# Gated attention and feed-forward: the small transposes put on VectorE in 32x32 blocks, and TensorE's step put in another order

## The chip, the cores and the metric

The kernel runs on one core of one Trainium2 chip. A core has five engines with queues of their own: TensorE (PE in the rows, and PEld for its loading of weights), VectorE (DVE), ScalarE (ACT), GpSimd (POOL) and SyncE (SP), which issues most of the transfers here. Sixteen DMA engines move data. The metric is the time of one execution in microseconds (us) on the device; lower is better.

## The reference, cut to what matters

Everything is fp32. Attention has 32 query heads in 8 groups; the four heads of a group share one 64-wide slice of the context, which is both key and value. Then comes a feed-forward with one pair of matrices for each of 16 blocks of 128 permuted columns.

```python
x = x + jnp.tanh(g_xattn[0]) * attention(_layernorm(x), ctx, ctx, mask)
x = x + jnp.tanh(g_ffn[0]) * ffn(_layernorm(x), up, down, perm)
# x (16, 224, 2048), ctx (16, 750, 512), mask (224, 750), up (16, 128, 512), down (16, 512, 128)
scores = jnp.einsum('bsgrd,btgd->bgrst', xq, xk) / math.sqrt(64) + mask
probs = softmax(scores)
out = jnp.einsum('bgrst,btgd->bsgrd', probs, xv)
# ffn: gather columns by perm, @up, gelu, @down, scatter back
```

## The kernel before, in words

The program has three stages, one after another: `attention`, `feed_forward`, `transpose_back`. The change is in the first, and at the seams to the others.

Attention works in **pairs**: one of 16 batches and two of the 8 groups, 64 pairs in all, four to a batch; u is the pair's number and n = u & 3. A pair has 7 **steps** (j = 0 to 6; m counts them through). Partition p of a step's 128 rows holds head r = p // 32 and one of 32 queries, so that 7 steps make 224 queries by 4 heads. A step has three parts on TensorE:

- **scores** (L386): for each of the two groups (gg), 128 rows by 750 keys. Queries and keys are each cut into a high and a low part of type fp32r (`q_hi`, `q_lo`, `k_hi`, `k_lo`), and three products are added, 12 matmuls in all. They need 64 partitions of channels, so queries and keys must stand transposed, channels on partitions.
- **transposes of the probabilities** (`turn_probs`, L398): 2 groups by 6 slices of 125 keys, three slices to a PSUM bank.
- **value product** (`weigh`, L417): steps 0 to 3 of a pair are one chunk (512 columns), steps 4 to 6 another (384 columns); each chunk's 6 slices of keys are spread over three later steps, two at a time.

Between them, VectorE adds the mask and takes the row minimum of the negated scores (`mask_and_max`, L648), ScalarE takes the exponentials and their sums (L524), and both copy the turned probabilities out of PSUM: ScalarE three banks of a step (L534), VectorE one (L659). The order on each engine is written out by hand in its `period(u, n)`. On TensorE a step is: turn group 0 of the last step, scores, a piece of the value product, turn group 1 of the last step.

Four other things are transposed for each pair, all of them on TensorE in full 128x128 blocks against the identity, into the bank `m_ps` or `o_ps`: the keys (`turn_keys`, L343, 6), the normalized queries (`turn_queries`, L353, 7), the attention's result back to rows (`turn_back`, L361, 7), and the new x of the pair (`turn_x1`, L370, 7), which is stored transposed in DRAM. Each needs copies out of PSUM by ScalarE and VectorE (`keys_out`, `keys_low`, `queries_out`, `queries_low`, `att_evacuate`, `normalize`, `x1t_out`), and the waits on `m_ps` chain them through the steps. GpSimd normalizes the next pair's x (L293, L299) and adds x to the result (L311). VectorE takes the statistics of the next batch's x (`take_stats`, L619) in the seven steps of the pair with n = 2, for which the batch's x is fetched in the pair with n = 1 (`load_x`, L212, SP's queue), after that pair's keys and values.

`feed_forward` gathers rows of the stored x1, works on 448 columns at a time, and reads the mean and deviation of each column from DRAM. `transpose_back` turns 28 tiles of 128 rows and stores each to the output.

## Time and profile before

| | us |
|---|---|
| median of 3 runs | 3448.75 (3432.43 to 3456.43) |
| the profiled execution, its own time | 3461.16 |
| its span | 3459.1 |
| first mask step begins | 36.2 |
| last mask step begins | 2450.4 |
| last stage, from about | 3300 |

By busy time TensorE leads with 2965.8 us (86% of the span), then VectorE with 2252.5 us (65%), ScalarE with 2090.9 us (60%) and GpSimd with 924.8 us (27%). These are averages over three stages with different limits: attention takes about 2470 us, the feed-forward about 820 us, the last stage about 160 us. A row of a group of instructions reads: line, engine, operation, what is written from what, shapes, count, then busy time, mean duration of one in ns, and the idle time of the engine just before such instructions with what ended it. A matmul's end is modelled, so what a dense run of matmuls costs is read from the start of one row to the start of the next.

### The profile page before, as it was taken

The numbers are of one execution on the slowest core, as the hardware profiler recorded it, in microseconds if no ns is written. First come the engines' busy times: TensorE is split into PE (matmuls) and PEld (weight loads), VectorE is DVE, ScalarE is ACT, GpSimd is POOL, SyncE is SP. The second block draws the span as 40 slices with busy tenths as digits, with TensorE's granted clock in tenths as the row PEclk, the third lists the DMA queues.
The fourth block names the chain that finished last, engine by engine and source line by source line (L and its number), as shares of the span: only waits on it lengthen the run. The fifth ranks groups of instructions, "written<-read, shape, count | busy, mean of one in ns | idle before, by whom it ended". The sixth has DMA issues, their size and how long they took to land. (4 is left out here: it accounts for less than half of the span.)

```text
span 3459.1 us, 62965 instructions
## 1 busy us (share of the span) xinstructions
PE 2965.8 (86%) x19140; PEld 2106.3 (61%) x19140; DVE 2252.5 (65%) x4099; ACT 2090.9 (60%) x4127; POOL 924.8 (27%) x664
## 2 busy tenths in 40 slices
PE   5998999899899989989999998999588888888754
PEld 3665656555565666556555555566377777777644
DVE  3666666566566656665666656666379899999611
ACT  3666666666666666666666666667355665555411
POOL 1111111211111121111111111111276667776300
PEclk9999999999999999999999999999789999999966
DMA  4221312132121213222131212211232222221199
GB/s 80 52 54 31 57 38 51 30 63 50 34 53 42 51 30 57 46 44 51 36 60 31 54 46 47 51 37 32 66 109 76 91 76 97 97 97 64 68 349 326
DMA packets 330820, 244.31 MB, mean 71 GB/s; under 512 B 124272, under 2 KB 320624, under 8 KB 322672
## 3 DMA queue, kind: packets, MB, share of 16 engines
q1 hardware_dynamic: 321840, 152.04, 20.6%
q0 software_dynamic: 4608, 58.72, 4.3%
q10 hardware_dynamic: 4032, 29.36, 2.1%
q8 instruction: 171, 2.80, 0.4%
q14 instruction: 169, 1.38, 0.1%
HBM read 151.99 MB, written 88.11 MB: 69 GB/s over the span
## 5 line engine op out<-in xcount | busy, mean ns | idle before, releaser
L524 ACT ACTIVATE probs<-neg_scores,neg_max 128x750 f32<-128x750 f32 x896 | 824.9, 921 | 759.0 <-DVE neg_max L648 759.0
L398 PEld LDWEIGHTS pt_ps<-ident,probs 128*125 128x125 f32 x5376 | 663.8, 189 | 595.7 <-issue 397.3
L398 PE MATMUL pt_ps<-ident,probs 128*125 128x128 f32 x5376 | 824.6, 290 | 215.4 <-ACT probs_t L534 153.1
L648 DVE CUSTOM_DVE_ANT_0 neg_scores<-s_ps,mask_sb 128x750 f32<-128x750 f32 x896 | 805.1, 936 | 125.5 <-PE s_ps L386 89.1
L417 PE MATMUL o_ps<-probs_t,values 125*64 125x512 f32 (+1 forms) x3072 | 681.5, 561 | 4.3 <-issue 3.7
L659 DVE COPY probs_t<-pt_ps 125x384 f32<-125x384 f32 x448 | 249.8, 558 | 660.9 <-PE pt_ps L398 660.9
L534 ACT ACTIVATE probs_t<-pt_ps 125x384 f32<-125x384 f32 x1344 | 609.8, 487 | 61.7 <-PE pt_ps L398 50.9
L311 POOL TENSOR_TENSOR x_pair<-att_n,x_raw 128x512 f32<-128x512 f32 (+1 forms) x128 | 146.4, 1144 | 1719.2 <-DVE att_n L674 1719.2
L1031 DVE TENSOR_TENSOR hid_lo<-hid,hid_hi 128x896 fp32r<-128x896 f32 x256 | 417.6, 1671 | 46.2 <-ACT hid_hi L1012 45.1
L1006 ACT ACTIVATE hid<-up_ps 128x896 f32<-128x896 f32 x256 | 235.3, 919 | 334.4 <-PE up_ps L971 288.1
L417 PEld LDWEIGHTS o_ps<-probs_t,values 125*64 125x64 f32 x3072 | 191.9, 139 | 289.7 <-issue 288.8
L386 PE MATMUL s_ps<-k_hi,q_hi 64*128 64x512 f32 (+1 forms) x1792 | 281.7, 393 | 1.4 <-DVE q_lo L640 1.4
L980 PE MATMUL dn_ps<-hid_hi,w_hi 128*128 128x448 f32 x512 | 197.4, 386 | 92.8 <-DVE xg L1036 92.5
L386 PE MATMUL s_ps<-k_lo,q_hi 64*128 64x512 f32 (+1 forms) x1792 | 235.0, 340 | 0.0
L386 PE MATMUL s_ps<-k_hi,q_lo 64*128 64x512 f32 (+1 forms) x1792 | 234.1, 339 | 0.0
L1012 ACT ACTIVATE hid_hi<-hid 128x896 fp32r<-128x896 f32 x256 | 228.3, 943 | 0.0
L969 PE MATMUL up_ps<-x_hi,w_hi 128*128 128x448 f32 x512 | 192.5, 376 | 33.8 <-DVE x_lo L1024 33.8
L908 POOL TENSOR_TENSOR xnorm<-centered,rstd_w 128x448 f32<-128x448 f32 x128 | 193.5, 1512 | 93.2 <-DVE x_lo L1024 72.9
L902 POOL TENSOR_TENSOR centered<-xg,mean_w 128x448 f32<-128x448 f32 x128 | 183.9, 1437 | 36.0 <-DMA xg<-x1t_scratch,rows_of 12.9
L970 PE MATMUL up_ps<-x_lo,w_hi 128*128 128x448 f32 x512 | 191.3, 374 | 0.0
L971 PE MATMUL up_ps<-x_hi,w_lo 128*128 128x448 f32 x512 | 191.0, 373 | 0.0
L982 PE MATMUL dn_ps<-hid_hi,w_lo 128*128 128x448 f32 x512 | 190.5, 372 | 0.0
(77 smaller groups left out, 3672.7 us busy)
## 6 DMA issues: line engine op xcount, KB each, us to landing
x_raw<-in_x_dram SPq DMA_DIRECT2D x64, 448.0 KB, 9.8
x1t_scratch<-x1t_sb SPq DMA_DIRECT2D x128, 224.0 KB, 3.2
z_in<-zt_scratch SPq DMA_DIRECT2D x28, 1024.0 KB, 16.3
out_dram<-z_out ACTq DMA_DIRECT2D x28, 1024.0 KB, 7.8
keys<-in_ctx_dram SPq DMA_DIRECT2D x64, 375.0 KB
values<-in_ctx_dram SPq DMA_DIRECT2D x64, 375.0 KB
w_raw<-in_L_ffn_up_dram SPq DMA_DIRECT2D x16, 256.0 KB, 2.7
w_raw<-in_L_ffn_down_dram SPq DMA_DIRECT2D x16, 256.0 KB, 3.1
```

What stands on the lines that cost most here:

```text
L386: last = pe.matmul(s_ps[gg][:, c0:c1], q[slot][rows, at], key[slot][rows, c0:c1], start=(k == 0), stop=(k == 2))
L398: last = pe.transpose(pt_ps[half][0:TT, k * P:(k + 1) * P], probs[gg][:, t * TT:(t + 1) * TT], ident[:, :])
L417: last = pe.matmul(o_ps[rows, 0:width], values[slot][:, t, rows], probs_t[c][gg][:, :, t, :], start=(t == 0), stop=(t == NT - 1))
L524: act.activation(probs[gg][:, :], neg_scores[gg][:, :], ACT.Exp, bias=neg_max[:, s:s + 1], scale=-1.0, accum_out=row_sum[:, s // (2 * NJ), ...
L534: act.activation(probs_t[c][gg][:, j - c * CH[0], half * HALF:(half + 1) * HALF, :], pt_ps[half][0:TT, 0:HALF * P], ACT.Copy).then_inc(pt_ ...
L648: dve.tensor_tensor_reduce(out=neg_scores[gg][:, :], in0=s_ps[gg][:, 0:T], in1=mask_sb[:, j, :], scale=-1.0, scalar=3.0e38, op0=ALU.add, o ...
L659: dve.tensor_copy(probs_t[c][gg][:, j - c * CH[0], HALF:NT, :], pt_ps[1][0:TT, 0:HALF * P].rearrange("p (t c) -> p t c", c=P)).then_inc(pt ...
L908: pool.tensor_tensor(xnorm[par][:, :], centered[:, :], rstd_w[:, cols(c)], ALU.mult).then_inc(x_normed, 1)
L980: pe.matmul(dn_ps[:, 0:COLS], w_hi[hh][:, w], hid_hi[par][:, m, :], start=(m == 0), stop=False)
L1006: act.activation(hid[par][:, at, :], up_ps[half][:, :, 0:COLS], ACT.Gelu).then_inc(gelu_done, 1)
L1012: act.activation(hid_hi[par][:, at, :], hid[par][:, at, :], ACT.Copy).then_inc(hid_hi_done, 1)
L1031: dve.tensor_tensor(hid_lo[par][:, at, :], hid[par][:, at, :], hid_hi[par][:, at, :].bitcast(F32), ALU.subtract).then_inc(hid_lo_done, 1)
```

## The change

The layout of channels is quartered: a partition block of 32 now holds 32 channels or 32 rows, so that turning every 32x32 block by itself is all the turning that keys, queries, result and x1 need. VectorE does these turns (`transpose`, which works on 32x32 blocks), TensorE only those of the probabilities. x and keys are therefore fetched in runs of 32 floats (128 bytes) where runs of 64 and 128 floats stood; x in 16 transfers of a batch for 4, keys in 8 of a pair for 1. The cut into high and low parts, and the division by the sums, are GpSimd's now; the sums of a row sit on other partitions than the result does, and 16 small transfers from SBUF to SBUF bring them there for each pair (`spread_sums`). TensorE's step is scores, all 12 transposes of the last step's probabilities, value product; the bank `m_ps` is a third bank for turned probabilities. The second chunk's value product is spread over four steps (1, 2, 2 and 1 slices). Rows of x1 stand in another order, so the columns' means are stored in runs of 4 bytes for 28, and each output tile in 4 transfers of 32 rows.

```diff
-    x_view = x.rearrange("b (p j) (g r d) -> b r p j g d", j=NJ, g=NG, r=NR)
-    ctx_view = ctx_in.rearrange("b (t p) (n c) -> b n p t c", p=TT, n=NPAIR)
+    x_view = x.rearrange("b (p j) (n gg r dh i) -> b n gg dh p j r i", j=NJ, n=NPAIR, gg=2, r=NR, dh=2)
+    keys_view = ctx_in.rearrange("b t (n a i) -> b n a t i", n=NPAIR, a=NR)
+    values_view = ctx_in.rearrange("b (t p) (n c) -> b n p t c", p=TT, n=NPAIR)
...
-        pt_ps = [ps(f"pt_ps{i}", 512) for i in range(2)]
+        pt_ps = [ps(f"pt_ps{i}", 512) for i in range(3)]
         o_ps = ps("o_ps", 512)
-        m_ps = ps("m_ps", 512)
-        sums_ps = m_ps[:, CH[1] * P:CH[1] * P + NJ]
+        sums_ps = pt_ps[1][:, HALF * P:HALF * P + NJ]
...
+                for n in range(NPAIR):
+                    for gg in range(2):
+                        for dh in range(2):
+                            at = DH * gg + PJ * dh
+                            dst = x_raw[at:at + PJ, par, n].rearrange("p j (r i) -> p j r i", r=NR)
+                            sp.dma_start(dst, x_view[b, n, gg, dh]).then_inc(x_arrived, 16)
...
+                whole = T // PJ
+                for a in range(NR):
+                    rows = slice(PJ * a, PJ * (a + 1))
+                    src = keys_view[batch_of(u), n & 3, a]
+                    sp.dma_start(keys[slot][rows, 0:whole, :],
+                                 src[0:whole * PJ, :].rearrange("(c q) i -> q c i", q=PJ)).then_inc(keys_in[slot], 16)
+                    sp.dma_start(keys[slot][PJ * a:PJ * a + T - whole * PJ, whole, :],
+                                 src[whole * PJ:T, :]).then_inc(keys_in[slot], 16)
...
+            def spread_sums(u, slot):
+
+                sp.wait_ge(expd, (u + 1) * (2 * NJ))
                 sp.sem_inc(sp_passed, 1)
-                sp.wait_ge(xt_dve, u + 1)
+                await_(sp, inverted, u)
                 sp.sem_inc(sp_passed, 1)
                 for gg in range(2):
-                    sp.dma_start(x1t_view[u & 3, gg][:, :, bass.ds(batch_of(u) * SQ, SQ)],
-                                 x1t_sb[DH * gg:DH * (gg + 1)].rearrange("p r q j -> p r (q j)")
+                    for dh in range(2):
+                        at = DH * gg + PJ * dh
+                        for r in range(NR):
+                            sp.dma_start(sums[at:at + PJ, r, :],
+                                         row_sum[PJ * r:PJ * (r + 1), slot, gg, :]).then_inc(sums_in, 16)
...
+                if exists(u - 1, PAIRS):
+                    spread_sums(u - 1, 1 - slot)
...
+                if n == 1 and exists(u + 3, PAIRS):
+                    await_(sp, added, (u - 1) * 2)
+                    sp.sem_inc(sp_passed, 1)
+                    sp.wait_ge(x_arrived, (u + 3) * 64)
+                    sp.sem_inc(sp_passed, 1)
+                    load_x(batch_of(u + 3), batch_of(u + 3) & 1)
...
+            def split_keys(u, slot):
+
+                pool.wait_ge(k_turned, u + 1)
+                pool.sem_inc(pool_passed, 1)
+                src = keys_t[:, :, :].rearrange("p c q -> p (c q)")[:, 0:T]
+                pool.tensor_copy(k_hi[slot][:, :], src).then_inc(k_hi_out, 1)
+                pool.wait_ge(k_hi_out, u + 1)
+                pool.sem_inc(pool_passed, 1)
+                pool.tensor_tensor(k_lo[slot][:, :], src, k_hi[slot][:, :].bitcast(F32),
+                                   ALU.subtract).then_inc(k_lo_out, 1)
+
+            def split_queries(u, slot):
+                pool.wait_ge(q_turned, u + 1)
+                pool.sem_inc(pool_passed, 1)
+                pool.tensor_copy(q_hi[slot][:, :], q_t[:, :]).then_inc(q_hi_out, 1)
+                pool.wait_ge(q_hi_out, u + 1)
+                pool.sem_inc(pool_passed, 1)
+                pool.tensor_tensor(q_lo[slot][:, :], q_t[:, :], q_hi[slot][:, :].bitcast(F32),
+                                   ALU.subtract).then_inc(q_lo_out, 1)
+            def normalize(u, c):
+
+                pool.wait_ge(att_turned, u * 2 + c + 1)
+                pool.sem_inc(pool_passed, 1)
+                pool.wait_ge(gated_inv, u + 1)
+                pool.sem_inc(pool_passed, 1)
+                j0, j1 = chunk(c)
+                part_of = att[:, j0:j1, :].rearrange("p j (r i) -> p j r i", r=NR)
+                inv = row_inv[:, :, j0:j1].rearrange("p r j -> p j r").unsqueeze(3).to_broadcast([P, j1 - j0, NR, PJ])
+                pool.tensor_tensor(part_of, part_of, inv, ALU.mult).then_inc(normed, 1)
...
+                slot = n & 1
+                if exists(u + 1, PAIRS):
+                    split_keys(u + 1, 1 - slot)
+                if exists(u - 1, PAIRS):
+                    normalize(u - 1, 0)
+                    add_x(u - 1, n - 1, 1 - slot, 0)
                 if next_batch(u, n):
                     deviation(batch_of(u + 1))
                 if exists(u + 1, PAIRS):
-                    normalize_x(u + 1)
+                    normalize_x(u + 1, n + 1)
+                    split_queries(u + 1, 1 - slot)
                 if exists(u - 1, PAIRS):
-                    add_x(u - 1, 1 - (n & 1), 0)
+                    normalize(u - 1, 1)
+                    add_x(u - 1, n - 1, 1 - slot, 1)
...
-                    if late:
-                        turn_probs(m - 1, 0)
                     if here:
                         scores(u, slot, j)
+
+                    if late:
+                        pe.wait_ge(expd, m * 2 - 1)
+                        await_(pe, pt_act, m * 3 - 3)
+                        turn_probs(m - 1, 0, 0)
+                        await_(pe, pt_dve, m - 1)
+                        if next_batch(u, n) and j == 0:
+                            sum_partitions(batch_of(u + 1), 0, NJ, sums_ps)
+                        if next_batch(u, n) and j == 1:
+                            pe.wait_ge(stat_v, batch_of(u + 1) * STEPS + 2)
+                        if next_batch(u, n) and j == 2:
+                            sum_partitions(batch_of(u + 1), 1, NJ, sums_ps)
+                        if next_batch(u, n) and j == 3:
+                            pe.wait_ge(stat_v, batch_of(u + 1) * STEPS + 7)
+                        turn_probs(m - 1, 0, 1)
+                        pe.wait_ge(expd, m * 2)
+                        turn_probs(m - 1, 1, 0)
+                        pe.wait_ge(pt_act, m * 3 - 2)
+                        turn_probs(m - 1, 1, 1)
...
-                    if before and 2 <= j <= 4:
-                        weigh(u - 1, 1 - slot, 1, (2 * j - 4, 2 * j - 3))
-
-                    if late:
-                        turn_probs(m - 1, 1)
...
+                    if before and 1 <= j <= 4:
+                        weigh(u - 1, 1 - slot, 1, {1: (0,), 2: (1, 2), 3: (3, 4), 4: (5,)}[j])
...
+            def turn_keys(u, slot):
+
+                dve.wait_ge(keys_in[slot], (u >> 1) * 128 + 128)
+                await_(dve, k_lo_out, u)
+                dve.transpose(keys_t[:, :, :], keys[slot][:, :, :]).then_inc(k_turned, 1)
+
+            def turn_queries(u):
+                dve.wait_ge(normalized, u + 1)
+                await_(dve, q_lo_out, u)
+                dve.transpose(q_t[:, :], xn[:, :, :].rearrange("p j f -> p (j f)")).then_inc(q_turned, 1)
...
+            def turn_back(u, c):
+                dve.wait_ge(weighed, u * 2 + c + 1)
+                await_(dve, added, u * 2 - 1 + c)
+                j0, j1 = chunk(c)
+                dve.transpose(att[:, j0:j1, :].rearrange("p j f -> p (j f)"),
+                              o_ps[:, 0:(j1 - j0) * P]).then_inc(att_turned, 1)
...
+                dve.wait_ge(sums_in, (u + 1) * 256)
...
+            def turn_x1(u, slot, c):
...
+                dve.transpose(x1t_sb[:, :, j0:j1, :].rearrange("p r j q -> p j r q"),
+                              x1_pair[slot][:, j0:j1, :].rearrange("p j (r i) -> p j r i", r=NR)).then_inc(x1_turned, 1)
...
+                    if late:
+                        probs_out(u - int(j < 1), (j - 1) % NJ)
+                    if before and j == 0:
+                        turn_back(u - 1, 0)
+                    if nxt and j == 0:
+                        turn_keys(u + 1, 1 - slot)
+                    if next_batch(u, n) and j == 0:
+                        spread(triples, C // 2, NJ, sums_ps, of_next(mean, batch_of(u + 1)), part[:, 0:NJ],
+                               (batch_of(u + 1) * STEPS, batch_of(u + 1) * 2))
                     if before and j == 1:
-                        normalize(u - 1, 0)
-                    if second and j in (2, 3, 4, 5):
-                        x1_stats(u - 2, slot, (n - 2) % NPAIR, {2: (0, 1), 3: (2, 3), 4: (4, 5), 5: (6,)}[j])
+                        invert(u - 1)
...
+                    if before and j == 3:
+                        turn_x1(u - 1, 1 - slot, 0)
+                        x1_stats(u - 1, 1 - slot, n - 1, (0, 1, 2, 3))
+                    if before and j == 4:
+                        turn_back(u - 1, 1)
+                    if nxt and j == 4:
+                        turn_queries(u + 1)
+                    if before and j == 6:
+                        turn_x1(u - 1, 1 - slot, 1)
+                        x1_stats(u - 1, 1 - slot, n - 1, (4, 5, 6))
...
-    stat_view = stat_dram.rearrange("s (b p j) -> s p b j", b=B, j=NJ)
+    stat_view = stat_dram.rearrange("s (b j p) -> s p b j", b=B, j=NJ)
...
+                for k in range(NR):
+                    b, j = divmod(i * NR + k, NJ)
+                    act.dma_start(out_view[b, j], z_out[s][k * PJ:(k + 1) * PJ, :]).then_inc(stored[s], 16)
```

TensorE, the step with j = 4 in the last batch, before: `s_ps` are scores, `pt_ps` the turned probabilities, `o_ps` the value product, `m_ps` the shared bank.

```order
L398 MATMUL pt_ps<-ident,probs 125x128 x6
L386 MATMUL s_ps<-k_hi,q_hi 128x512 x2
L386 MATMUL s_ps<-k_hi,q_hi 128x238 x2
L386 MATMUL s_ps<-k_lo,q_hi 128x512 x2
L386 MATMUL s_ps<-k_lo,q_hi 128x238 x2
L386 MATMUL s_ps<-k_hi,q_lo 128x512 x2
L386 MATMUL s_ps<-k_hi,q_lo 128x238 x2
L417 MATMUL o_ps<-probs_t,values 64x384 x4
L398 MATMUL pt_ps<-ident,probs 125x128 x6
L343 MATMUL m_ps<-ident,keys 128x125 x2
```

The same step of the changed kernel (one slice of the value product stands here, since the second chunk is spread over four steps):

```order
L427 MATMUL s_ps<-k_hi,q_hi 128x512 x2
L427 MATMUL s_ps<-k_hi,q_hi 128x238 x2
L427 MATMUL s_ps<-k_lo,q_hi 128x512 x2
L427 MATMUL s_ps<-k_lo,q_hi 128x238 x2
L427 MATMUL s_ps<-k_hi,q_lo 128x512 x2
L427 MATMUL s_ps<-k_hi,q_lo 128x238 x2
L436 MATMUL pt_ps<-ident,probs 125x128 x12
L452 MATMUL o_ps<-probs_t,values 64x384 x2
```

The six transposes that stood ahead of the scores now stand behind them with the other six, and no transposes of keys, queries, result or x1 are left.

VectorE, from the end of one step's masks into the next step's, last batch, before (j = 6 to j = 0; the ISA rows are the mask and minimum of a group, `neg_max` alone the read of the minimum):

```order
L659 COPY probs_t<-pt_ps 125x384
L674 SCALAR_TENSOR_TENSOR att_n<-m_ps,gate,row_inv 128x384
L665 RECIPROCAL row_inv<-row_sum 128x14
L648 ISA neg_scores,neg_max<-s_ps,mask_sb 128x750
L648 ISA neg_max 128x1
```

And in the changed kernel, from j = 0 to j = 1:

```order
L602 ISA neg_scores,neg_max<-s_ps,mask_sb 128x750
L602 ISA neg_max 128x1
L611 COPY probs_t<-pt_ps 125x384
L618 STREAM_TRANSPOSE att<-o_ps 128x512
L590 STREAM_TRANSPOSE keys_t<-keys 128x768
L602 ISA neg_scores,neg_max<-s_ps,mask_sb 128x750
```

The turn of the result and that of the next pair's keys now stand between the masks of step 0 and those of step 1, on an engine that takes its instructions in order. At j = 4 the result's second part (384) and the queries (896) stand likewise, at j = 3 and j = 6 the two parts of x1 with their statistics.

GpSimd, from the end of the loop into the last batch, before:

```order
L189 REGISTER_ALU
L189 COMPARE_AND_BRANCH
L311 TENSOR_TENSOR x_pair<-att_n,x_raw 128x384
L293 TENSOR_TENSOR xc<-x_raw,mean 128x896
L299 TENSOR_TENSOR xn<-xc,rstd 128x896
L311 TENSOR_TENSOR x_pair<-att_n,x_raw 128x512
```

And in the changed kernel:

```order
L191 REGISTER_ALU
L191 COMPARE_AND_BRANCH
L346 CAST k_hi<-keys_t 128x750
L349 TENSOR_TENSOR k_lo<-keys_t,k_hi 128x750
L370 TENSOR_TENSOR att<-att,row_inv 128x512
L382 TENSOR_TENSOR x_pair<-att,x_raw 128x512
L333 TENSOR_TENSOR xc<-x_raw,mean 128x896
L339 TENSOR_TENSOR xn<-xc,rstd 128x896
L355 CAST q_hi<-q_t 128x896
L358 TENSOR_TENSOR q_lo<-q_t,q_hi 128x896
L370 TENSOR_TENSOR att<-att,row_inv 128x384
L382 TENSOR_TENSOR x_pair<-att,x_raw 128x384
```

Four operations of a pair have become ten.

## Rows read from the trace of the kernel before

**Rows 1.** Busy time by stretch: start and end, length, engines, clock, DMA share, GB/s

```profile
60.00:2000.00 1940.00, 1764.23 (x12479) 1154.35 (x12481) 1211.21 (x2732) 1286.04 (x2870) 303.13 (x215) 0.98 0.23 46
...
3300.00:3459.00 159.00, 73.23 (x400) 66.31 (x400) 31.74 (x26) 26.50 (x26) 0.00 (x0) 0.70 1.05 341
```

**Rows 2.** Line L648, the mask: durations min/median/max in ns, first and last start

```profile
L648 DVE CUSTOM_DVE_ANT_0 neg_scores<-s_ps,mask_sb x896: 928/935/943, 36.2 to 2450.4; 128x750 f32<-128x750 f32 x180
```

**Rows 3.** Order of time, TensorE: start, length (us), instruction, count [idle before]

```profile
2419.29 1.94 PE L417 MATMUL o_ps<-probs_t,values 125*64 125x512 f32 x8
2421.16 0.92 PE L398 MATMUL pt_ps<-ident,probs 128*125 128x128 f32 x6
...
2427.43 0.89 PE L398 MATMUL pt_ps<-ident,probs 128*125 128x128 f32 x6 [0.72 <-ACT probs_t L534]
2428.26 0.61 PE L386 MATMUL s_ps<-k_hi,q_hi 64*128 64x512 f32 x4
...
2429.48 1.51 PE L417 MATMUL o_ps<-probs_t,values 125*64 125x384 f32 x8
2430.92 0.92 PE L398 MATMUL pt_ps<-ident,probs 128*125 128x128 f32 x6
2431.68 0.49 PE L370 MATMUL m_ps<-ident,x_pair 128*128 128x128 f32 x3
2432.29 0.89 PE L398 MATMUL pt_ps<-ident,probs 128*125 128x128 f32 x6
2433.11 0.61 PE L386 MATMUL s_ps<-k_hi,q_hi 64*128 64x512 f32 x4
```

**Rows 4.** Groups of instructions from 60 to 2449.5 us, TensorE's transposes

```profile
L398 PE MATMUL pt_ps<-ident,probs 128*125 128x128 f32 x5310 | 812.8, 289 | 207.7 <-ACT probs_t L534 148.3 <-issue 32.0 <-DVE probs_t L659 20.1
...
L353 PE MATMUL m_ps<-ident,xn 128*128 128x128 f32 x441 | 69.2, 274 | 0.0
L370 PE MATMUL m_ps<-ident,x_pair 128*128 128x128 f32 x434 | 68.8, 276 | 0.0
...
L343 PE MATMUL m_ps<-ident,keys 125*128 125x125 f32 x372 | 60.2, 270 | 0.0
...
L361 PE MATMUL o_ps<-ident,att_t 128*128 128x128 f32 x252 | 38.3, 275 | 0.0
...
L361 PE MATMUL m_ps<-ident,att_t 128*128 128x128 f32 x186 | 30.4, 273 | 0.0
```

**Rows 5.** The same groups, ScalarE and VectorE

```profile
L524 ACT ACTIVATE probs<-neg_scores,neg_max 128x750 f32<-128x750 f32 x886 | 815.7, 921 | 742.9 <-DVE neg_max L648 742.9
...
L534 ACT ACTIVATE probs_t<-pt_ps 125x384 f32<-125x384 f32 x1329 | 603.1, 487 | 59.6 <-PE pt_ps L398 48.9
...
L659 DVE COPY probs_t<-pt_ps 125x384 f32<-125x384 f32 x443 | 247.0, 558 | 651.4 <-PE pt_ps L398 651.4
...
L524 ACT ACTIVATION_READ_ACCUMULATOR probs<-neg_scores,neg_max 128x1 f32 x886 | 170.5, 192 | 0.0
...
L685 DVE BATCH_NORM_STATS2 stats<-x_pair 128x128 f32 x392 | 97.0, 283 | 0.0
...
L619 DVE BATCH_NORM_STATS2 triples<-x_raw 128x6 f32 x98 | 66.8, 682 | 58.1 <-DMA x_raw<-in_x_dram 58.1
...
L692 DVE COPY x1t_sb<-m_ps 128x384 f32<-128x384 f32 x62 | 54.7, 882 | 0.0
```

**Rows 6.** The same groups, GpSimd

```profile
L299 POOL TENSOR_TENSOR xn<-xc,rstd 128x896 f32<-128x896 f32 x62 | 104.5, 1685 | 76.8 <-PE m_ps L353 71.6 <-POOL xc L293 5.1
...
L311 POOL TENSOR_TENSOR x_pair<-att_n,x_raw 128x512 f32<-128x512 f32 x63 | 81.0, 1286 | 210.7 <-DVE att_n L674 210.7
```

**Rows 7.** Groups of instructions from 2500 to 3200 us, GpSimd in the feed-forward

```profile
L902 POOL TENSOR_TENSOR centered<-xg,mean_w 128x448 f32<-128x448 f32 x117 | 167.6, 1433 | 32.3 <-DMA xg<-x1t_scratch,rows_of 12.1 <-issue 11.6 <-DMA rstd_w<-stat_scratch 7.7
```

**Rows 8.** Order of time, SP's issues and VectorE around one batch's x

```profile
389.63 1.68 SPq L226 DMA_DIRECT2D x1t_scratch<-x1t_sb  x2
...
395.51 0.27 SPq L218 DMA_DIRECT2D values<-in_ctx_dram  x1
396.43 12.46 SPq L212 DMA_DIRECT2D x_raw<-in_x_dram  x4
...
415.54 0.69 DVE L619 BATCH_NORM_STATS2 triples<-x_raw 128x6 f32 x1 [4.05 <-DMA x_raw<-in_x_dram]
```

**Rows 9.** Order of time, the start: SP's issues, VectorE's first wait

```profile
1.20 0.42 SPq L231 DMA_DIRECT2D gate<-in_g_ffn_dram  x1
1.66 8.22 SPq L212 DMA_DIRECT2D x_raw<-in_x_dram  x4
...
16.57 4.25 DVE L619 BATCH_NORM_STATS2 triples<-x_raw 128x6 f32<-128x512 f32 x7 [16.57 <-DMA x_raw<-in_x_dram]
```

**Rows 10.** Transfers by issue: KB each, median us to landing

```profile
stat_scratch<-mean SPq DMA_DIRECT2D x8, 1.8 KB, 1.5
```

444 lines of the change are left out of this document (139 added, 305 removed).

## The prediction, made before the changed kernel was run

> **What bounds the kernel now.** I read busy time by stretch first [rows 1]. From 60 to 2000 us, inside attention, TensorE is busy 1764 of 1940 us at a granted clock of 0.98 (2.4 GHz nearly throughout), ScalarE 1286, VectorE 1211, GpSimd 303, the DMA engines 23%. In the last stage the DMA share is 1.05 and no engine is busy half the time. So attention is TensorE's, and the change works there.
>
> The mask's line then gives the pace [rows 2]: 447 steps lie between its first and last start, 2413 us, or 5.40 us a step and **37.8 us a pair**.
>
> Next, TensorE in order of time [rows 3]. From start to start, scores cost 1.22 us (2428.26 to 2429.48), a first half of the probabilities' transposes 0.76, a second half 0.82, two slices of value product 1.44 (384 columns) or 1.87 (512). Seven steps of 1.22 + 1.58 and three pieces of each width make 7 x 2.80 + 3 x 1.87 + 3 x 1.44 = **29.5 us** of dense work. The other transposes, five rows [rows 4], are busy 69.2 + 68.8 + 60.2 + 38.3 + 30.4 = 266.9 us in 2389.5 us, which hold 63.2 pairs: 4.2 us a pair. That leaves 37.8 - 29.5 - 4.2 = 4.1 us in which TensorE waits. Of it 207.7 / 63.2 = 3.3 us stand ahead of the probabilities' transposes, 148.3 / 63.2 = 2.35 us of that for ScalarE's copies out of the two banks; the row at 2427.43 shows one, 0.72 us.
>
> **The change, part by part.** *Transposes off TensorE.* All 27 go: -4.2 us a pair.
>
> *The new order and the third bank.* The 2.35 us of waiting for ScalarE should go. After the scores of step m TensorE turns step m - 1, whose exponentials had a whole step to finish, and only the last three slices re-use a bank of the same step. ScalarE's step is at most 2 x (0.921 + 0.192) + 3 x 0.487 = 3.7 us, VectorE's 2 x 0.936 + 0.558 = 2.4 us [rows 5], both under 29.5 / 7 = 4.2. ScalarE loses its copies of keys, queries, result and x1. The other 1.7 us (4.1 - 2.35), among them the wait for a batch's x (58.1 us in all [rows 5]), I leave in.
>
> *Turns on VectorE.* A pair has 512 + 384 + 768 + 896 + 896 = 3456 columns to turn. No row shows this operation. The nearest are VectorE's copies of 384 columns, 558 ns (1.45 ns a column) when plain and 882 ns (2.30) when it reorders; below lies the statistics row with 682 ns for 512 (1.33) [rows 5]. I take the plain copy, for the blocks are contiguous: 5.0 us a pair in all, paid for by the copies and subtractions that go. What matters is where they stand. At j = 0, 1280 columns (1.86 us) come between the end of a value product and the masks of step 1. Those scores take 1.22 us, and behind them TensorE has 1.58 + 0.72 us (one slice) before it needs masks that take 1.87 + 0.2: so the cover is 1.22 + 2.30 - 2.07 = 1.45 us: **+0.4 us a pair**. At j = 4 a piece of 512 columns follows, so the cover is 1.22 + 1.58 + 1.87 - 2.07 = 2.6 us: nothing. At 2.30 ns the two places cost 1.5 + 0.3 us.
> The Trainium skill (VectorE: DVE Perf Modes, section The three transpose paths) gives VectorE 311 ns for 128x128 in bf16, in 32x32 blocks, and TensorE 390 ns for the full one. If that held for a stream of fp32 columns (2.43 ns each, an estimate from that page), j = 0 and j = 4 would cost 1.7 + 0.5 us and the time would be some 112 us longer than my sum; no row here shows it.
>
> *GpSimd.* Its columns in a pair become 2 x 750 + 6 x 896 = 6876 (the keys' two parts; the queries' two parts, x centred and scaled, the result scaled, x added). At 1.88 ns (1685 for 896) to 2.51 ns (1286 for 512) [rows 6] that is 13 to 17 us of 31. It cuts the keys from the middle of step 0 on, the queries after j = 4 with one step in hand. Cover: TensorE's work on the present pair. Nothing.
>
> *Transfers.* The sums of a pair are 16 issues on SP's queue at 0.27 to 0.42 us [rows 8, 9], 4.3 to 6.7 us, from the last exponential on; the inverse needs them about 8 us into the pair. It just fits. Keys become 8 issues and 3000 packets for 750, with a pair's time to land. x is the question. Today 7168 packets of 256 bytes take 19.1 us from first issue (396.43) until VectorE goes on (415.54), after waiting 4.05 us [rows 8]. Now they are 14336 of 128 bytes: 19.1 us if bytes set the pace, 38.2 if packets do; between them I take 28.7. They are issued about 1 + 5.5 + 1.7 + 3.4 = 11.6 us into the pair with n = 1 (sums, two stores, keys at the 8.22 us for 7168 packets of [rows 9]) and so land at about 40 us; the statistics at j = 1 of the next pair want them at 31.6 + 4.7 + 1.2 + 1.9 + 0.6 = 40. Nothing, on the edge.
> The Trainium skill (DMA: Bandwidth & Descriptors, sections Why small descriptors are slow and How a descriptor splits into AXI transactions) counts 8 + 3 cycles for 256 bytes, and 4 + 3 or 8 + 3 for 128 bytes by where they start. By the mean, 9 to 11, x would take 31.3 us and VectorE would wait some 2 us a batch, 25 us in all.
>
> *Start and seams.* x lands 1.5 times as late, 14.9 us becoming 22.4 [rows 9], and GpSimd's cuts (3292 columns, 6 to 8 us) replace some 3 us of copies: +12 us until the first mask. The means in runs of 4 bytes, 448 packets for 64, landed in 1.5 us [rows 10]; at 2.7 ns a packet (19.1 / 7168) the first costs 1 us, the others lie beside the feed-forward. Three more output issues a tile, 1 us on ScalarE, hide under a tile's 159 / 28 = 5.7 us of transfer [rows 1]. +3 us together.
>
> **Sum.** A pair is 29.5 + 1.7 + 0.4 = 31.6 us, 6.2 less; 64 pairs: -397. Against the profiled execution's own 3461 us: 3461 - 397 + 12 + 3 = 3079. That execution stands 12 us over the median of the runs, so **3067 us**.
>
> **Rivals.**
> *x and the sums come late.* At 38.2 us x lands 10 us late at j = 1 of every pair with n = 2, and that pair's sums stand behind it in the same queue; some 1.3 us of that is covered. 8.7 x 15 batches = 130: 3197 us. For it: the start's four issues took SP 8.22 us, 1.15 ns a packet [rows 9], so packets have a price of their own. Against: the bytes are the same.
> *Turns are dear on VectorE*, 2.30 ns: 1.4 us more a pair, 93 in all: 3160 us. For it: the reordering copy's row. Against: that one writes strided elements.
> *The order gives nothing*, because ScalarE's chain of copy, exponential, two copies, exponential, 3.7 us, trips over a step's waits as now: 2.35 x 64 = 150: 3217 us. Against: only the last three slices now wait within their step.
> *GpSimd becomes the bound, slower than before.* Keys turned, then its 6876 columns in order, then x1 turned, the next masks and the next keys turned on VectorE (about 8 us) is a loop; it reaches 37.8 us at (37.8 - 8) / 6876 = 4.3 ns a column. For it: in the feed-forward GpSimd pays 1433 ns for 448 columns, 3.2 ns [rows 7], so its price depends on its neighbours; at 4.5 ns a pair is 38.9 us and the time 3448 + 70 + 15 = 3533. Against: in attention, beside the same masks, it pays 1.9 to 2.5, and at 3.2 the loop is 30 us.
>
> **Numbers.** Forecast 55%, late x 15%, dear turns 14%, order gives nothing 5%, GpSimd the bound 6%, several upper ends together, about where it was, 5%. Runs of this kernel tell 1% from no change; faster by over 1% is 89%, within 5%, slower 6%. Low end: half of the 1.7 us and the 0.4 go too, 1.25 x 64 = 80 under, 2985. High end: late x and half the dear turns together, 3250.
>
> **What would show it.** Steps of 4.2 to 4.6 us between scores where 4.85 stands (2428.26 to 2433.11 [rows 3]); TensorE's idle time ahead of the probabilities' transposes under 60 us in all; a VectorE turn of 768 columns near 1.1 us (over 1.8 is the second rival); no wait of VectorE for x or for the sums over 2 us; GpSimd 13 to 17 us busy a pair, and no wait of the first scores of a pair for the low parts. It is wrong if TensorE waits at a pair's first scores or after j = 0 by more than 2 us.

## The result, and the profile after

| | us |
|---|---|
| before, median of 4 runs beside it | 3452.59 (3432.43 to 3460.89) |
| after, median of 4 runs | 3345.31 (3344.41 to 3350.95) |
| ratio, with its 95% interval | 0.9727 (0.9698 to 0.9756) |
| forecast | 3067 (2985 to 3250) |

The change is faster by 107 us, where 385 had been forecast: the sign was right, the size wrong, and 3345 lies outside the range. The pace comes from the mask's line again. Its first and last start, and the busy time of the same stretch, in the kernel after (they answer to [rows 1, 2]):

```profile
60.00:2000.00 1940.00, 1757.49 (x11812) 1127.60 (x11808) 1288.02 (x2907) 1201.67 (x2665) 730.30 (x556) 0.94 0.27 50
```

```profile
L602 DVE CUSTOM_DVE_ANT_0 neg_scores<-s_ps,mask_sb x896: 899/935/943, 39.3 to 2305.1; 128x750 f32<-128x750 f32 x180
```

447 steps in 2265 us are 35.5 us a pair, where 31.6 had been forecast (37.8 before), and the granted clock fell from 0.98 to 0.94. The pairs of a batch are not alike: by the first of a step's two masks they take, on average, 31.9 us (n=0), 33.8 (n=1), 37.5 (n=2) and 39.0 (n=3). So most steps are as dense as forecast, and a few are very long. A long one, in a pair with n=2, is shown here, TensorE in order of time (start, length, engine, line, instruction; in brackets the idle time before it and who ended it):

```profile
532.76 0.61 PE L427 MATMUL s_ps<-k_hi,q_hi 64*128 64x512 f32 x4
533.21 0.51 PE L427 MATMUL s_ps<-k_lo,q_hi 64*128 64x512 f32 x4
533.56 0.50 PE L427 MATMUL s_ps<-k_hi,q_lo 64*128 64x512 f32 x4
533.99 1.76 PE L436 MATMUL pt_ps<-ident,probs 128*125 128x128 f32 x12
535.68 1.51 PE L452 MATMUL o_ps<-probs_t,values 125*64 125x384 f32 x8
541.89 0.99 PE L427 MATMUL s_ps<-k_hi,q_hi 64*128 64x512 f32 x4 [4.70 <-DVE neg_max L602]
...
544.10 2.93 PE L436 MATMUL pt_ps<-ident,probs 128*125 128x128 f32 x12
```

The first row begins the scores of step 2. Those of step 3, at 541.89, wait 4.70 us for the minimum of VectorE's masks of step 2. VectorE in the same stretch says why those are late:

```profile
532.35 0.55 DVE L611 COPY probs_t<-pt_ps 125x384 f32<-125x384 f32 x1
537.77 0.33 DVE L624 RECIPROCAL row_inv<-sums 128x28 f32<-128x28 f32 x1 [4.87 <-DMA sums<-row_sum]
538.26 0.24 DVE L627 TENSOR_SCALAR row_inv<-row_inv,gate 128x28 f32<-128x28 f32 x1 [0.16 <-DVE row_inv L624]
538.85 1.29 DVE L574 BATCH_NORM_STATS2 triples<-x_raw 128x6 f32 x2 [0.35 <-issue]
540.05 0.92 DVE L602 CUSTOM_DVE_ANT_0 neg_scores<-s_ps,mask_sb 128x750 f32<-128x750 f32 x1
```

It stood at the inverse of the sums, and behind that stood two operations of the next batch's statistics (1.29 us), and then the masks of step 2. And SyncE's queue shows where the sums were:

```profile
508.71 14.57 SPq L228 DMA_DIRECT2D x_raw<-in_x_dram  x16
523.55 0.35 SPq L241 DMA_DIRECT2D values<-in_ctx_dram  x1
525.21 11.39 SPq L253 DMA_DIRECT2D sums<-row_sum  x16
537.12 1.56 SPq L260 DMA_DIRECT2D x1t_scratch<-x1t_sb  x2
```

Sixteen issues take 11.39 us, 0.71 us each, where 0.27 to 0.42 had been taken. In the pairs with n=1 and n=2 they begin 0.9 and 0.6 us before the pair's first mask (medians over the trace), the last of the sums land 11.0 and 11.8 us after it, and VectorE stands ready for the inverse at 7.1 us. In 400 to 2000 us the waits add up to these three (waiting engine and line, who ended it, us in all, times, longest):

```profile
DVE row_inv L624 <- DMA sums<-row_sum: 112.3, 36, 6.2
...
PE s_ps L427 <- DVE neg_max L602: 114.3, 33, 6.0
PE s_ps L427 <- issue: 37.5, 22, 2.1
```

The first long row behind the stall, 2.93 us for transposes that take 1.76 elsewhere, is the clock. Busy time by stretch (the number behind the engines is the granted clock): at the end of its 4.70 us without work TensorE gets the lower of its two levels, 1.2 GHz, for 6.8 us, and then the upper again. In 60 to 2000 us it had the lower level for 225 us in all, 75 us before the change.

```profile
541.00:547.80 6.80, 5.91 (x28) 4.66 (x30) 5.85 (x14) 5.17 (x12) 3.78 (x3) 0.50 0.31 48
547.80:565.00 17.20, 17.20 (x126) 10.98 (x122) 12.88 (x30) 10.84 (x25) 4.84 (x4) 1.00 0.09 23
```

The last pair of a batch, n=3, is late for two other reasons: its step 0 takes 8.30 us and its step 6, into the next batch, 8.55 (medians), where 4.83 and 4.79 stand for n=1. Step 6 is taken up with the experiment on spare products. VectorE in step 0, and GpSimd beside it:

```profile
567.71 0.94 DVE L590 STREAM_TRANSPOSE keys_t<-keys 128x768 f32<-128x768 f32 x1
568.57 0.13 DVE L550 TENSOR_SCALAR mean<-pt_ps 128x7 f32 x1
568.85 0.80 DVE L553 TENSOR_TENSOR triples<-triples,mean 128x14 f32<-128x14 f32 x1 [0.15 <-DVE mean L550]
569.69 0.18 DVE L556 TENSOR_TENSOR triples<-triples 128x14 f32<-128x14 f32 x1
569.90 1.70 DVE L558 SCALAR_TENSOR_TENSOR triples<-triples 128x14 f32<-128x14 f32 x1
```

```profile
568.81 0.81 POOL L346 CAST k_hi<-keys_t 128x750 fp32r<-128x750 f32 x1 [9.12 <-DVE keys_t L590]
569.80 1.77 POOL L349 TENSOR_TENSOR k_lo<-keys_t,k_hi 128x750 fp32r<-128x750 f32 x1 [0.18 <-POOL k_hi L346]
```

Two operations of 14 columns take 0.80 and 1.70 us and end at 569.65 and 571.60, when GpSimd's two end (569.62 and 571.57); the one between, in GpSimd's gap, takes 0.18.

Last, the transfers of the statistics at the start of the feed-forward (KB each, median us to landing), which answer to [rows 10]:

```profile
stat_scratch<-mean SPq DMA_DIRECT2D x8, 1.8 KB, 5.4
stat_scratch<-rstd SPq DMA_DIRECT2D x8, 1.8 KB, 7.8
```

From the start of the last step's mask to the end it is 1040 us, where it was 1010 before.

### The profile page after: what moved, and what is told of

Its sections match the earlier page's. It is cut to its first block and busy times, and to the rows that moved or that the text cites. A ratio compares the mean times of both kernels' runs of the same rounds, so it can differ in the third digit from the quotient of the medians.

```text
span 3344.0 us, 62964 instructions
## 1 busy us (share of the span) xinstructions
PE 2820.3 (84%) x17412; PEld 1991.7 (60%) x17412; DVE 2247.9 (67%) x4099; ACT 1896.2 (57%) x3679; POOL 1403.5 (42%) x1050
## 5 line engine op out<-in xcount | busy, mean ns | idle before, releaser
L520 ACT ACTIVATE probs_t<-pt_ps 125x384 f32<-125x384 f32 x1344 | 600.1, 479 | 513.4 <-PE pt_ps L436 512.1
L436 PE MATMUL pt_ps<-ident,probs 128*125 128x128 f32 x5376 | 848.7, 304 | 0.1
L436 PEld LDWEIGHTS pt_ps<-ident,probs 128*125 128x125 f32 x5376 | 708.3, 201 | 157.2 <-issue 103.6
L452 PE MATMUL o_ps<-probs_t,values 125*64 125x512 f32 (+1 forms) x3072 | 693.6, 567 | 0.9 <-DVE att L618 0.9
L427 PEld LDWEIGHTS s_ps<-k_hi,q_hi 64*128 64x128 f32 x1792 | 138.3, 191 | 513.2 <-DVE neg_max L602 269.2
L346 POOL CAST k_hi<-keys_t 128x750 fp32r<-128x750 f32 x64 | 51.8, 809 | 641.3 <-DVE keys_t L590 641.3
L427 PE MATMUL s_ps<-k_hi,q_lo 64*128 64x512 f32 (+1 forms) x1792 | 241.1, 343 | 21.3 <-issue 21.3
L370 POOL TENSOR_TENSOR att<-att,row_inv 128x512 f32<-128x512 f32 (+1 forms) x128 | 123.7, 966 | 273.8 <-DVE row_inv L627 262.1
L355 POOL CAST q_hi<-q_t 128x896 fp32r<-128x896 f32 x64 | 59.5, 930 | 419.0 <-DVE q_t L595 419.0
```

The source lines that it names most:

```text
L427: last = pe.matmul(s_ps[gg][:, c0:c1], q[slot][rows, at], key[slot][rows, c0:c1], start=(k == 0), stop=(k == 2))
L436: last = pe.transpose(pt_ps[pt_bank(gg, half)][0:TT, k * P:(k + 1) * P], probs[gg][:, t * TT:(t + 1) * TT], ident[:, :])
L452: last = pe.matmul(o_ps[rows, 0:width], values[slot][:, t, rows], probs_t[c][gg][:, :, t, :], start=(t == 0), stop=(t == NT - 1))
L520: act.activation(probs_part(j, gg, half), pt_ps[pt_bank(gg, half)][0:TT, 0:HALF * P], ACT.Copy).then_inc(pt_act, 1)
```

## The experiments

The kernel before was timed again beside each group; its median lay between 3437 and 3453 us, so that differences of less than some 15 us between kernels of different groups are not read here. Sums_pe, invert_late, spread_first and sums_pe_spread ran together, so did idle_issues, split_waits, late_no_x and stat_groups, and so did stat_turned and two_banks.

**The sums by TensorE (sums_pe).** 3122.0 us (3121.0 to 3130.8), ratio 0.9093 (0.9063 to 0.9123).

```diff
-                            sp.dma_start(sums[at:at + PJ, r, :],
-                                         row_sum[PJ * r:PJ * (r + 1), slot, gg, :]).then_inc(sums_in, 16)
...
+                for gg in range(2):
+                    rows = slice(DH * gg, DH * (gg + 1))
+                    last = pe.matmul(rows_ps[rows, :], same[:, rows],
+                                     apart[:, gg].rearrange("p r j -> p (r j)"), start=True, stop=True)
...
+                dve.tensor_tensor(apart[:, :, :, :], row_sum[:, slot].unsqueeze(2).to_broadcast([P, 2, NR, NJ]),
+                                  quarter[:, :].unsqueeze(1).unsqueeze(3).to_broadcast([P, 2, NR, NJ]),
+                                  ALU.mult).then_inc(set_apart, 1)
...
-                dve.reciprocal(row_inv[:, :, :], sums[:, :, :]).then_inc(inverted, 1)
+                dve.reciprocal(row_inv[:, :, :], rows_ps.rearrange("p (r j) -> p r j", r=NR)).then_inc(inverted, 1)
```

> The row sums no longer go through SyncE's queue: VectorE sets them apart by quarter (one product of 56 columns) and two small TensorE products against the 0/1 matrix `same` bring them to the turned layout, in place of 16 transfers of 11.2 to 11.6 us a pair. Theory A (the 16 issues, at 0.70 us each, end about 12 us into the pair, VectorE's inverse in step 1 waits for them 112 us in 44 pairs, the masks behind it are late, and TensorE pays again at half clock after each stall): VectorE's wait for the sums goes; pairs n=1 fall from 33.8 to about 31.5 us and n=2 from 37.5 to about 31.5 to 32.5, the last pair's wait of 7.4 us goes too: 16 x (2.3 + 5.5) + 7 = about -130 us, 3345 -> 3190 to 3240, granted clock of the attention stretch up from 0.94 to at least 0.95. Rival B (the short transfers of x and of the keys, not the sums' issues, hold up the pairs n=1 and n=2; or another wait stands right behind): less than 40 us, 3305 to 3350. Rival C (TensorE's products and VectorE's longer step 0 cost what the transfers did): within 1% of 3345.

The direction is theory A's and the size is larger, 223 us against about 130. The pairs with n=0, 1, 2 all take 30.8 us; n=3 takes 37.0. The lower clock level was granted for 55 us in 60 to 2000 us, for 225 in the change, so the stalls cost more than their length. The surplus of some 90 us over what was expected is followed up at the queue behind the waits and at the loop's seam, the place where one pass of the loop over batches ends and the next begins.

**The inverse a step later (invert_late).** 3247.0 us (3240.9 to 3248.4), ratio 0.9451 (0.9424 to 0.9479).

```diff
-                    if before and j == 1:
+                    if before and j == 2:
                         invert(u - 1)
```

> All 16 transfers stay; VectorE takes the inverse of the sums at the end of step 2 instead of step 1, one line moved. Theory A (the issues end about 12 us into the pair and are waited for only because the inverse stands at about 8 us): the wait shrinks from 112 us in 44 pairs to under 25, without any transfer less; about -80 to -120 us, 3345 -> 3225 to 3265, if GpSimd's product by the inverse and its sum with x (2.1 us of work) still end before the turn of x + attention in step 3. Rival B (transfers hold up the pairs by themselves, whoever waits): the wait moves to another line, -30 us or less. Rival D (the delay goes on along GpSimd's order: its next x is late for the turn of the queries in step 4): VectorE waits 1 to 3 us a pair in steps 3 or 4, and the time is within 1% of 3345.

As theory A has it: 98 us less with not one transfer less. The wait shrank less than it had asked, from 112.3 to 56.6 us and not to under 25:

```profile
DVE row_inv L624 <- DMA sums<-row_sum: 56.6, 20, 5.5
```

It stands mostly in pairs with n=2, whose step 2 is now the long one (8.95 us).

**The same without most loads of x (late_no_x).** 3176.1 us (3172.3 to 3180.1), ratio 0.9232 (0.9191 to 0.9274).

```diff
-                    load_x(batch_of(u + 3), batch_of(u + 3) & 1)
+                    if isinstance(u, int):
+                        load_x(batch_of(u + 3), batch_of(u + 3) & 1)
+                    else:
+                        sp.sem_inc(x_arrived, 256)
```

> The kernel with the inverse in step 2, in which x is loaded for the first two batches only and later batches work on these (a part of the input is left out: the transfers, not the work). Theory A with the queue (in n=2 the sums start 1.7 us or more late, since 16 issues of x at 0.91 us each, 14.6 us, and the values stand ahead of them on SyncE's queue): the wait of 56.6 us for the sums in n=2 goes, step 2 of n=2 falls from 8.96 to about 4 us and its pair from 35.3 to about 31 us; n=0, n=1 and n=3 stay as they are; 3247 - 15 x 4.5 = about 3180. Rival B (the packets of x in the DMA engines slow the sums' transfers): the sums' time from issue to landing falls as well, from 1.7 us to under 1.3, and n=1 moves too. Rival H (n=2 is late for the statistics that VectorE takes there): n=2 stays at 35 us, 3235 to 3255.

It stands on the kernel with the later inverse and leaves out the transfers of x from the third batch on; these batches work on the x of the first two, so that the result is not the reference's. 3180 was expected and 3176 came. The pair with n=2 falls from 35.3 to 30.6 us, and the wait is

```profile
DVE row_inv L627 <- DMA sums<-row_sum: 13.6, 20, 1.2
```

From issue to landing the sums take 1.7 us with and without x, so it is the place in SyncE's queue, behind x's issues, and not the traffic. This holds where the pair with n=1 is short: with the later inverse the sums of n=2 begin 1.9 us after the pair's first mask, and 0.6 us before it without x's issues (medians). In the change itself they begin 0.6 us before it with x's issues, against 0.9 in n=1, so that x's issues delay them by no more than 0.3 us there. That n=2 is longer than n=1 in the change lies mostly in its step 1, 9.4 us against 7.0: the sums land 0.8 us later, and the two operations of statistics stand between the inverse and the masks.

**Sixteen issues that nobody waits for (idle_issues).** 3078.4 us (3077.5 to 3084.1), ratio 0.8955 (0.8914 to 0.8995); it stands on the kernel with both edits (sums_pe_spread, below), which has 3071.9.

```diff
+                for k in range(16):
+                    rows = slice(PJ * (k // 4), PJ * (k // 4 + 1))
+                    if n == 0:
+                        sp.dma_start(spare[rows, k, 0:NJ], mask_sb[PJ * (k % 4):PJ * (k % 4 + 1), 0, 0:NJ]).then_inc(spare_in, 16)
+                    elif n == 1:
+                        sp.dma_start(spare[rows, k, 0:NJ], mask_view[:, k % NJ, 0:NJ]).then_inc(spare_in, 16)
+                    elif n == 2:
+                        sp.dma_start(spare[rows, k, :], mask_sb[PJ * (k % 4):PJ * (k % 4 + 1), 0, 0:PJ]).then_inc(spare_in, 16)
+                    else:
+                        sp.dma_start(spare[:, k, 0:NJ], mask_sb[:, 0, 0:NJ]).then_inc(spare_in, 16)
```

> The kernel with the sums by TensorE and the spread first, and on SyncE's queue, at the place where the change issues the sums, 16 transfers a pair into a spare tile that nobody reads. In the pairs that begin with n=1 they have the sums' form (on-chip to on-chip, 32 partitions of 28 bytes), with n=2 the source is in DRAM, with n=3 the rows are 128 bytes long, with n=0 all 128 partitions take part. Theory A (the issues cost time only through VectorE, which waits for the last of them): within 1% of the kernel without them, 3060 to 3100, and all pairs with n=0 to 2 stay at 30.8 us. Rival B (issues on the queue hold up the pair by themselves, through later keys, values and stores): pairs grow by 2 us or more, 3180 or more. On the price of one issue: if the form with 28 bytes on chip costs 0.6 to 0.7 us again and the DRAM source 0.3 to 0.4, it is the on-chip source that is dear; if all four forms cost about the same, it is a row of many short issues as such; if 128 partitions cost 4 times as much, it is the number of packets.

Within 1%, and the pairs with n=0 to 2 stay at 30.8 us: sixteen issues a pair cost nothing that these runs can tell from zero where nobody waits. The four forms by line, durations of one issue in ns (min/median/max):

```profile
L256 SPq DMA_DIRECT2D spare<-mask_sb x208: 584/591/1324, 442.0 to 1964.9; - x104
```

```profile
L258 SPq DMA_DIRECT2D spare<-in_mask_SxS_ff_dram x208: 326/421/2402, 475.6 to 1993.0; - x104
```

```profile
L260 SPq DMA_DIRECT2D spare<-mask_sb x192: 584/591/1521, 503.6 to 1903.3; - x192
```

```profile
L262 SPq DMA_DIRECT2D spare<-mask_sb x208: 567/601/1523, 409.3 to 1935.0; - x104
```

From on chip to on chip an issue is 0.59 to 0.60 us whatever its size, 28 or 128 bytes a partition, 32 or 128 partitions; from DRAM 0.42. The number of packets does not set it.

**The spread ahead of the turn of the keys (spread_first).** 3298.7 us (3293.0 to 3317.5), ratio 0.9618 (0.9578 to 0.9659).

```diff
-                    if nxt and j == 0:
-                        turn_keys(u + 1, 1 - slot)
                     if next_batch(u, n) and j == 0:
                         spread(triples, C // 2, NJ, sums_ps, of_next(mean, batch_of(u + 1)), part[:, 0:NJ],
                                (batch_of(u + 1) * STEPS, batch_of(u + 1) * 2))
+                    if nxt and j == 0:
+                        turn_keys(u + 1, 1 - slot)
```

> In the last pair of a batch VectorE works out the spread of the means ahead of the turn of the keys instead of behind it, so that GpSimd's split of the keys (0.81 + 1.79 us) no longer runs beside the two VectorE operations of 14 columns that read two tiles. Theory E (these two waited for GpSimd's whole instruction: 0.80 and 1.70 us, where they took 0.18 us in the kernel before): the two rows fall to about 0.18 us each, step 0 of n=3 from 8.3 to about 5.5 us. But the sums then wait: they land at the same time as before, so that the wait of 1.07 us ahead of the inverse at n=3 grows to 3 to 3.5 us (theory A), and the time falls by only 0 to 15 us, 3330 to 3345. Rival F (the sums are no bound): the whole 2.5 to 3 us for each of 15 batches come through, about -40 us, 3300 to 3310. Rival G (the two operations are slow for another reason, such as their place after a turn): they stay at 0.8 and 1.7 us and nothing changes.

Theory E held: the operation of 1.70 us is now

```profile
L558 DVE SCALAR_TENSOR_TENSOR triples<-triples x16: 180/182/183, 23.8 to 2100.8; 128x14 f32<-128x14 f32 x16
```

But that the sums would take it all back was wrong. Their wait at n=3 did grow, as here to 2.44 us,

```profile
563.67 0.33 DVE L624 RECIPROCAL row_inv<-sums 128x28 f32<-128x28 f32 x1 [2.44 <-DMA sums<-row_sum]
```

yet 47 us came through, which is rival F's size. Step 0 of n=3 went from 8.30 to 6.15 us, step 1 from 4.21 to 5.58, and step 2 from 5.31 to 3.43 (medians).

**GpSimd waits instead (split_waits).** 3070.3 us (3068.4 to 3072.5), ratio 0.8924 (0.8884 to 0.8964), on the kernel with the sums by TensorE alone (3122.0).

```diff
+                if next_batch(u, n):
+                    pool.wait_ge(stat_v, batch_of(u + 1) * STEPS + 6)
                 if exists(u + 1, PAIRS):
                     split_keys(u + 1, 1 - slot)
```

> The kernel with the sums by TensorE, VectorE's order as in the change (spread behind the turn of the keys); but in the last pair of a batch GpSimd begins to split the keys only when the spread's five VectorE operations are done. Theory E (the two operations that read two tiles wait for GpSimd's instruction beside them): they fall from 0.80 and 1.70 us to about 0.18 us although they stand where they stood, step 0 of n=3 falls from 8.43 to about 6 us, and the time lands near that of the kernel with the spread first, 3065 to 3095 against 3122. Rival G (place behind a turn): the rows stay, 3115 to 3130.

VectorE's order is untouched, the operation stands behind the turn of the keys as in the change, and takes

```profile
L567 DVE SCALAR_TENSOR_TENSOR triples<-triples x16: 180/181/183, 24.2 to 1898.9; 128x14 f32<-128x14 f32 x16
```

So GpSimd's instruction beside it was the cause, and not its place, and the time is the expected one.

**Both (sums_pe_spread).** 3071.9 us (3065.2 to 3077.2), ratio 0.8942 (0.8911 to 0.8973).

> Both edits: sums by TensorE and the spread ahead of the turn of the keys. Theory A with E: what the second edit could not give alone it gives now: 2.5 to 4 us for each of 15 batches below the kernel with the sums by TensorE alone, so 35 to 60 us less than that one, about 3140 to 3200, and pairs n=3 from 39.0 to about 35 us. Rival F: the two edits add up as they stand alone. What no theory here takes away is the loop seam from n=3 to n=0 (steps of 8.5 and 6.05 us), so the mean pair should stay above 32 us.

It is 50 us less than with the sums alone, where the spread alone had given 47: the two edits add up, as rival F has it, and the size lies in the 35 to 60 us of A with E too. The time is below the 3140 to 3200 expected, and the mean pair below 32 us, because the kernel with the sums alone was faster than expected. Attention is now as forecast, busy time and mask's line:

```profile
60.00:2000.00 1940.00, 1907.53 (x13642) 1215.21 (x13640) 1439.61 (x3352) 1363.25 (x3023) 834.07 (x632) 1.00 0.28 54
```

```profile
L609 DVE CUSTOM_DVE_ANT_0 neg_scores<-s_ps,mask_sb x896: 899/935/942, 39.4 to 2042.4; 128x750 f32<-128x750 f32 x180
```

(2042.4 - 0.9 - 39.4) / 447 x 7 = 31.35 us a pair, TensorE busy 98% at a clock of 1.00.

**Two products that nobody reads (spare_products).** 3302.1 us (3301.1 to 3307.7), ratio 0.9592 (0.9562 to 0.9622).

```diff
+                        if before and j == 1:
+                            spare_products(u - 1, 1 - slot)
                         turn_probs(m - 1, 0, 1)
...
+                for gg in range(2):
+                    rows = slice(DH * gg, DH * (gg + 1))
+                    pe.matmul(rows_ps[rows, :], same[:, rows], row_sum[:, slot, gg, :], start=True, stop=True)
```

> The kernel after the change, sums by SyncE and all, with two small TensorE products a pair added whose result nobody reads, where the kernel with the sums by TensorE has its two: TensorE's instructions in the loop over batches stand as far apart as there. It asks which part of the 223 us of that kernel came from the loop's seam, where TensorE waits twice a batch for nothing that the profile shows (1.65 and 2.13 us, 22 times and 37.5 us in 400 to 2000 us) and there once (12 times, 20.0 us). Theory K (the number of these waits goes with the instructions that TensorE has in the loop): one wait a batch here too, the step from n=3 to n=0 falls from 8.50 to about 6.4 us, 16 x 2.1 = 34 us less, 3300 to 3320. Rival L (the second wait comes from the sums' traffic at that moment): 8.5 us stay, 3340 to 3355.

Theory K: 43 us less, with more work. TensorE's wait for which the profile shows no releaser ("issue") is

```profile
PE s_ps L434 <- issue: 22.1, 12, 2.1
```

once a batch instead of twice; the steps around the seam (n=3 to n=0, and step 0 of n=0) went from 8.55 + 6.06 to 7.69 + 4.09 us (medians), less in the first and more in the second than expected. The sums still go through SyncE here, and are waited for 131.0 us, 112.3 in the change. So some 43 of the 223 us of the kernel with the sums by TensorE are the seam's, and about 180 the sums'. Steps counted in the traces agree: with the sums by TensorE those two became 2.8 us shorter for each batch (means), some 42 us in all.

The profile's list of DMA queues has one, q8, that carries instructions in packets of 16 KB. Its line (packets, MB, share of the 16 engines) after the change, and with the two products:

```profile
q8 instruction: 158, 2.59, 0.3%
```

```profile
q8 instruction: 145, 2.38, 0.3%
```

Of waits over 0.9 us of that kind TensorE has 26 in attention after the change and 13 with the two products, 13 fewer, as there are 13 packets fewer. Each of these waits ends 1.2 to 2.1 us after one of q8's packets is through. That it is these packets that TensorE waits for is read from the times, and no run changes them alone.

**Statistics in three groups (stat_groups).** 3071.9 us (3069.4 to 3075.4), ratio 0.8933 (0.8902 to 0.8963), on the kernel with both edits.

```diff
-            for c in range(NC):
-                sp.wait_ge(deviated, c + 1)
+            for g, (c0, c1) in enumerate(GROUPS):
+                sp.wait_ge(deviated, g + 1)
...
+GROUPS = ((0, 1), (1, 2), (2, 8))
```

> The kernel with the sums by TensorE and the spread first, and in the feed-forward the means and deviations are stored in three groups of 1, 1 and 6 column blocks instead of eight, so that six times the wait for a store of 4-byte runs to land (5.4 and 7.8 us) goes. Theory S (the first eight column blocks go at the pace of store and load, about 10 us instead of 6, which is what the seam lost): GpSimd's wait for the loaded statistics falls from 43.6 us to under 20, from the last mask to the end 1025 becomes 1005 to 1015, 3050 to 3062. Rival T (the loads, which now come in two tiles of 224 KB a block, set the pace, or a store of six blocks takes six times as long): within 0.3% of 3072.

Nothing gained, which is nearest to rival T: the store of six blocks, six times the packets, takes 2.3 and 3.0 times as long to land as a block's 5.5 and 6.9 us in the kernel without the edit, and one wait of 23.4 us stands where six stood. GpSimd's wait for the loaded deviations is 30.8 us in 3 pieces, 37.6 in 7 without it.

```profile
stat_scratch<-mean SPq DMA_DIRECT2D x1, 10.5 KB, 12.7
stat_scratch<-rstd SPq DMA_DIRECT2D x1, 10.5 KB, 21.0
```

**Statistics turned on chip (stat_turned).** 3036.6 us (3033.7 to 3042.2), ratio 0.8823 (0.8792 to 0.8854).

```diff
+            for r in range(NR):
+                dve.tensor_copy(quart[block(r)[0], :], var[block(r)]).then_inc(quart_set, 1)
+            for r in range(NR):
+                dve.transpose(turned[0][block(r)[0], :], mean[block(r)]).then_inc(stat_turned, 1)
+            dve.wait_ge(deviated, 1)
+            dve.transpose(turned[1][:, :], rstd_q[:, :]).then_inc(stat_turned, 1)
...
+            pool.tensor_tensor(rstd_q[:, :], quart[:, :], power[:, 0:PJ], ALU.pow).then_inc(deviated, 1)
...
-                    sp.dma_start(stat_view[k][:, c * BC:(c + 1) * BC], tile_rows(t, c),
-                                 allow_slow_non_contiguous=True).then_inc(stat_stored, 16)
+                sp.dma_start(stat_view[k][0:whole], turned[k][0:whole, :]).then_inc(stat_stored, 16)
+                sp.dma_start(stat_view[k][whole:B * NJ], turned[k][P - B * NJ + whole:P, :]).then_inc(stat_stored, 16)
```

> The kernel with the sums by TensorE and the spread first; at the start of the feed-forward VectorE turns the means and the deviations in 32x32 blocks (nine small operations), GpSimd takes the power once over 32 columns instead of eight times over 14, and the statistics are stored in four transfers of 128-byte runs instead of sixteen of 4-byte runs (one store of six blocks in 4-byte runs had taken 12.7 and 21.0 us to land, seven times the packets at 2.3 to 2.7 times the time). Theory S (the packets of 4 bytes are what the seam waits for): the stores land in under 3 us, GpSimd's wait for the loaded statistics falls from 37.6 us to under 12, first product of the feed-forward 4 to 8 us earlier, from the last mask to the end 1025.5 becomes 990 to 1010, so 3040 to 3058 us. Rival T (the loads of two tiles of 224 KB a block set the pace, 3.3 and 4.6 us each): the wait stays over 25 us and the time within 0.3% of 3072.

35 us less, as theory S has it and a little more, and the fastest kernel here: 12% under the one before. From the start of the last step to the end it is 993 us, 1025.5 without the edit. The stores land in

```profile
stat_scratch<-stat_turned SPq DMA_DIRECT2D x2, 12.0 KB, 2.0
```

The single power over 32 columns is part of the edit, so the 35 us are of both together.

**The order without the third bank (two_banks).** 3882.6 us, a single run.

```diff
-            return (0, 1, 2, 0)[gg * 2 + half]
+            return (0, 1, 0, 0)[gg * 2 + half]
```

> The kernel with the sums by TensorE and the spread first, with the change's order but without its third bank: the third and fourth piece of a step's transposes go into the bank of the first. Theory O (the order alone gives nothing without the bank: the fourth piece now waits for ScalarE's copy of the third, which stands behind an exponential of this step and so behind this step's first mask: 1.23 scores, 0.94 mask, 0.92 + 0.19 exponential, 0.49 copy = 3.8 us after the step's start where TensorE gets there after 2.5): 1.0 to 1.8 us a step, 7 to 12 us a pair, 3500 to 3850 us, slower than the kernel before. Rival P (ScalarE runs ahead far enough): under 3 us a pair, below 3270.

Theory O, and worse than its range: most steps take 5.4 to 6.8 us, a pair 42 to 48 us, TensorE's transposes waiting for ScalarE's copies in nearly every step.

```profile
PE pt_ps L436 <- ACT probs_t L528: 346.1, 450, 2.7
```

Only this assignment to two banks was tried; another, such as alternating them, might cost less.

## Why the prediction was right or wrong

**The step that failed** is the term on the sums: they are "16 issues on SP's queue at 0.27 to 0.42 us [rows 8, 9], 4.3 to 6.7 us", and "It just fits." The path and the room were right: begun 0.9 us before the first mask, 6.7 us of issues and some 1.2 us more to land would have ended at 7.0 us, where VectorE gets to the inverse at 7.1. The price of an issue was wrong. Its bounds came from issues that load from DRAM [rows 8, 9]. An issue from on chip to on chip takes 0.59 us and the next begins 0.04 us later; sixteen take 10.1 to 12.7 us, and the last sums land 11.0 to 11.8 us after the first mask of the pairs with n=1 and n=2. The rows of before show no such transfer; the same queue's stores of x1, which also read on-chip memory, took 0.84 us each [rows 8] and should have been the upper bound: 13 us, not 6.7. The prediction had a rival for late sums, but made x's landing the cause; in the change x's issues move the sums of n=2 by 0.3 us at most, and the sums are late by themselves in n=1 too. Its price for a missed wait left out the clock as well: after the long stalls TensorE works at the lower level of its clock, for 6.8 us behind the one shown. Together the sums cost about 180 of the 278 us between forecast and result.

**No step named the next two.** The spread's operations beside GpSimd cost 50 us: the edit by which GpSimd waits brings them back to 0.18 us each. The prediction priced GpSimd's new work by its own columns and asked only who waits for its results, not whom it holds up meanwhile. The Trainium skill (SBUF — State Buffer, section SBUF: two separate sides) has the rule: a VectorE operation with two inputs from SBUF, the memory on chip, and a GpSimd operation that reads it share a pair of ports, and whoever starts first keeps it for the whole instruction. The rows agree: GpSimd starts 0.04 and 0.10 us earlier, and 0.80 and 1.70 us both end 0.03 us after GpSimd's 0.81 and 1.77. And some 43 us lie at the loop's seam, where TensorE's waits without a releaser come once or twice a batch by how many instructions the loop holds. The Trainium skill (Runtime: NRT & Kernel Launch, section Instruction fetch mechanics) says that instructions are fetched in blocks and that a branch out of the blocks at hand must wait for a fetch; the packets of q8, 13 fewer where there are 13 waits fewer, and the waits that end 1.2 to 2.1 us behind such a packet agree with it. Why two products more save a block in each pass stays open.

**What held.** With these removed the kernel takes 3071.9 us against the forecast 3067. That it comes so close is in part luck, for the errors of the parts offset each other. A pair takes 31.35 us (31.6 forecast), but an undisturbed pair takes 30.8 us where 29.5 + 0.4 had been taken (twelve transposes in a row cost 1.69 us, 533.99 to 535.68 above, and not 1.58), and the waits that remain are 31.35 - 30.8 = 0.55 us a pair and not 1.7. First mask at 39.3 us, +3 and not +12. From the last step's first mask to the end it is 1025.5 us, +16 and not +3: runs of 4 bytes, which were priced at 1 us for the first and as hidden for the others, and stat_turned gets 33 us back there.

*The order and the third bank*: TensorE's idle time ahead of the probabilities' transposes is 0.1 us in all, where it was 207.7 [rows 4] (under 60 had been asked); and without the bank, in the one assignment tried, the order is worth less than nothing. So the third rival, that the order gives nothing, is wrong for the change as it stands. *Turns on VectorE*: cheaper than taken, and the second rival falls. Groups of instructions, 60 to 2304 us (count, busy, mean ns, idle before):

```profile
L595 DVE STREAM_TRANSPOSE q_t<-xn 128x896 f32<-128x896 f32 x62 | 66.3, 1069 | 0.0
...
L590 DVE STREAM_TRANSPOSE keys_t<-keys 128x768 f32<-128x768 f32 x62 | 58.0, 936 | 0.0
L618 DVE STREAM_TRANSPOSE att<-o_ps 128x512 f32<-128x512 f32 x63 | 45.2, 717 | 84.5 <-PE o_ps L452 84.5
```

1.19 to 1.40 ns a column where 1.45 was taken (1.1 us had been asked for 768, 0.94 came). The estimate from the Trainium skill's figure (VectorE: DVE Perf Modes, section The three transpose paths), 2.43 ns, did not hold for these long fp32 streams. *x*: it lands in time, and the first rival is wrong as stated; VectorE never waits for it in attention after the start. *GpSimd* is busy 730.3 us in 1940 at 35.5 us a pair, 13.4 us (13 to 17 forecast), no first scores wait for the low parts, and the rival that ended slower is wrong.

Of the signs, "no wait of VectorE for x or for the sums over 2 us" is the one that pointed at the failed step: VectorE waits for the sums up to 6.2 us, and TensorE behind it up to 6.0. That TensorE would wait "after j = 0 by more than 2 us" came true in n=3, by the spread (3.07 us at 573.86).

## What to carry to other kernels

Price an issue on a queue by the nearest issue with the same kind of ends, and for a row of many multiply before calling it hidden. A chain of small transfers that ends in the wait of an engine that works in order delays all that stands behind the wait, here the masks and then TensorE, and TensorE's clock on top. A few bytes that change partitions were cheaper here as two tiny 0/1 products than as sixteen transfers. When work moves to GpSimd, ask which VectorE operations with two inputs will run beside it, even the smallest.

## What the runs showed of the hardware that was not expected

- SyncE's issue from on chip to on chip takes 0.59 to 0.60 us for 32x28 bytes, 32x128 bytes and 128x28 bytes alike, 0.42 us from DRAM.
- A VectorE operation of 14 columns with two inputs took 1.70 us beside a GpSimd instruction of 1.77 us, 0.18 us without.
- 2688 packets of 4 bytes to DRAM took 12.7 and 21.0 us to land, 448 of them 5.4 and 7.8; 96 runs of 128 bytes, more bytes, took 2.0 us.
- Two more small products in TensorE's loop made the kernel 43 us faster: 13 waits and 13 packets of 16 KB on the instruction queue fewer, and each such wait, of 0.9 us or more, ended 1.2 to 2.1 us behind one of these packets.
